# Output product and residual of three batches moved from the middle stage into the closing sets of the first attention

## What was changed

For batches 0 to 2 (groups 0 to 11, `NROW` = 12) the output product and the sum with x are made inside the last four sets of the first attention. Each of these sets carries 12 units of a new kind `y`: a unit is 128 tokens, two matmuls with 256 columns, and a DVE addition out of PSUM onto the rows of x that were loaded; a group is four units. SP loads a group of the attention's output and of x (512 KB each), and stores the summed rows (512 KB) to a new DRAM tensor `rr_d`. The middle stage loads these rows for groups 0 to 11 straight into `rr` and begins with the norm; groups 12 to 15 still go by the product and the sum there. The output weight is now loaded at the beginning of the closing sets.

```diff
+NROW = 12
 def load_stage(eng, kn, layer, wo, x_d):
-    eng.dma_start(kn["wo0"][:], wo)...
-    eng.dma_start(kn["o0"][:], kn["o_d"][0:D, 0:TG]...)...
-    eng.dma_start(kn["x0"][:], x_d[0:TG, :]...)...
+    if layer == 1:
+        ...                                  
+    rows = x_d if layer == 1 else kn["rr_d"]
+    eng.dma_start(kn["x0"][:], rows[0:TG, :]...)...

 # attend_phase
+    NY = N_SET - NX if layer == 0 else 0
+    YS = NROW // NHQ * TT
     def piece_at(S, place):
-        if not 0 <= it < NX or f"{s}{place}" not in places:
+        if not 0 <= it < NX + NY or f"{s}{place}" not in places:
             return None
         u, i = places[f"{s}{place}"]
-        return it * NU + u, i
+        if it < NX:
+            return it * NU + u, i
+        return (NX * NU + (it - NX) * YS + u - 1, i) if 1 <= u <= YS else None
 # SP
+                if kind == "y":
+                    if m == TT - 1:
+                        bg_ev.wait(sp, j)
+                        y_out.done(sp.dma_start(kn["rr_d"][X * TG:(X + 1) * TG, :].rearrange("(t p) d -> p t d", p=P), rows_s[:, X % 2]), X % 2)
+                    return
+            def load_rows(n):
+                b, gq = divmod(n, GB)
+                for u in range(2):
+                    o_out.wait(sp, u, (b + 1) * GB * NHQ // 2 - 1)
+                sp.dma_start(xt_s[:, n % 2], kn["o_d"][b * D:(b + 1) * D, gq * TG:(gq + 1) * TG].rearrange("(c p) t -> p c t", p=P)).then_inc(y_in[n % 2], 16)
+                sp.dma_start(rows_s[:, n % 2], after[1][n * TG:(n + 1) * TG, :].rearrange("(t p) d -> p t d", p=P)).then_inc(y_in[n % 2], 16)
+            def next_rows(j):
+                n, kind, t, *_ = unit(j)
+                if kind == "y" and t == TT - 1 and n + 2 < NROW:
+                    y_out.wait(sp, n % 2, n // 2)
+                    load_rows(n + 2)
+                if layer == 0 and S == NX * NST + 6:
+                    sp.dma_start(kn["wo0"][:], after[0]).then_inc(kn["stage_in"][0][0], 16)
+                    bg_ev.wait(sp, NX * NU - 1)
+                    ...
+                    load_rows(0)
+                    load_rows(1)
 # PE, project
+                    if kind == "y":
+                        it, u = NX + (j - NX * NU) // YS, (j - NX * NU) % YS + 1
+                        pe.wait_ge(y_in[X % 2], 32 * (X // 2 + 1))
...
+                    if kind == "y":
+                        lhs, rhs = xt_s[:, X % 2, i, m * P:(m + 1) * P], kn["wo0"][:, i, :]
 # DVE, evict
+                if kind == "y":
+                    bg_ps.wait(dve, j)
+                    dve.wait_ge(y_in[X % 2], 32 * (X // 2 + 1))
+                    bg_ev.done(dve.tensor_tensor(rows_s[:, X % 2, m], ps[:, bank, cols], rows_s[:, X % 2, m], ALU.add))

 # middle_phase, SP
             def load(g):
+                if g < NROW:
+                    sp.dma_start(rr[g % 2], rows(kn["rr_d"], g)).then_inc(rr_in[g % 2], 16)
+                    return
...
             for i in range(NG + 3):
-                if has(i + 2):
+                if 1 < i + 1 < NROW:
+                    n1.out.wait(sp, i - 1)
+                    load(i + 1)
+                if has(i + 2) and i + 2 >= NROW:
                     r1.wait(sp, (i - 1) * 2 + 1)
                     load(i + 2)
 # PE
-                if has(i):
+                if has(i) and i >= NROW:
                     ...
                         y1.done(token_rows(Y + half, o_s[i % QU], wo, half))
...
                         r1.wait(pe, i * 2 + half)
+                        if i < NROW:
+                            r2.wait(pe, (i - 1) * 2 + half)
                         y2.done(token_rows(Y + half, xt1[:, i % 2], wf, half))
 # DVE
                     for half in range(2):
+                        if i < NROW:
+                            r1.skip(dve)
+                            continue
+                        y1.wait(dve, (i - NROW) * 2 + half)
                         r1.done(dve.tensor_tensor(rr[v][:, halves(half)], ps[:, Y + half]..., xs[i % QU][:, halves(half)], ALU.add))
                     n1.take(dve, i, v, ...)
```

More of the change, by code:

```diff
@@ L73, in done, with skip @@
         ins.then_inc(self.sem, self.unit)
+    def skip(self, eng):
+        eng.sem_inc(self.sem, self.unit)
     def wait(self, eng, item, apart=False):
@@ L641, in load_stage @@
 def load_stage(eng, kn, layer, wo, x_d):
-    eng.dma_start(kn["wo0"][:], wo).then_inc(kn["stage_in"][layer][0], 16)
-    eng.dma_start(kn["o0"][:], kn["o_d"][0:D, 0:TG].rearrange("(c p) t -> p c t", p=P)).then_inc(kn["stage_in"][layer][1], 16)
-    eng.dma_start(kn["x0"][:], x_d[0:TG, :].rearrange("(t p) d -> p t d", p=P)).then_inc(kn["stage_in"][layer][2], 16)
+    if layer == 1:
+        eng.dma_start(kn["wo0"][:], wo).then_inc(kn["stage_in"][layer][0], 16)
+        eng.dma_start(kn["o0"][:], kn["o_d"][0:D, 0:TG].rearrange("(c p) t -> p c t", p=P)).then_inc(kn["stage_in"][layer][1], 16)
+    rows = x_d if layer == 1 else kn["rr_d"]
+    eng.dma_start(kn["x0"][:], rows[0:TG, :].rearrange("(t p) d -> p t d", p=P)).then_inc(kn["stage_in"][layer][2], 16)
 def attend_phase(nc, kn, layer, w, after):
@@ L689, in unit @@
     def unit(j):
+        if j >= NX * NU:
+            it, idx = divmod(j - NX * NU, YS)
+            return it * (YS // TT) + idx // TT, "y", idx % TT, idx % 2, None, P, O0 + (1 if idx < 6 else 0)
         X, u = divmod(j, NU)
@@ L739, in attend_phase @@
             vs = ph.sb("vs", [P, 2, 2, H, VW])
+            rows_s = vs[:].rearrange("p u t h n -> p u (t h n)").rearrange("p u (t d) -> p u t d", d=D)
+            y_in, y_out = [ph.sem(f"y_in{u}") for u in range(2)], ph.stores("y_out", 2)
         ps = kn["ps"]
@@ L813, in _ @@
                 v_out.start(sp)
+                y_out.start(sp)
                 sp.dma_start(g_r[FROWS:FROWS + 3], kn["ones_d"][:, 0:(KU - 1) * TG].rearrange("p (u t) -> p u t", u=KU - 1)).then_inc(ones_in, 16)
@@ L825, in _ @@
             for S in range(N + BACK):
+                if layer == 0 and S == NX * NST + 6:
+                    sp.dma_start(kn["wo0"][:], after[0]).then_inc(kn["stage_in"][0][0], 16)
+                    bg_ev.wait(sp, NX * NU - 1)
+                    for m in range(2):
+                        v_out.wait(sp, m, NX - 1)
+                    load_rows(0)
+                    load_rows(1)
                 if S == N - NST // 2:
+                    if layer == 0:
+                        y_out.wait(sp, 0, 0)
                     for u in range(2):
@@ L843, in _ @@
                     store_unit(unit_at(S - 5))
+                if 7 <= S < N + 7 and unit_at(S - 7) is not None:
+                    next_rows(unit_at(S - 7))
                 if S >= BACK:
@@ L849, in _ @@
                 o_out.wait(sp, u, NG // 2 - 1)
+                if layer == 0:
+                    y_out.wait(sp, u, NROW // 2 - 1)
         @block.tensor
@@ L865, in project @@
                     bg_ev.wait(pe, j - 1)
-                    if j % NU in behind:
-                        o_tr.wait(pe, X * GB + behind[j % NU])
+                    it, u = divmod(j, NU)
+                    if kind == "y":
+                        it, u = NX + (j - NX * NU) // YS, (j - NX * NU) % YS + 1
+                        pe.wait_ge(y_in[X % 2], 32 * (X // 2 + 1))
+                        if j == NX * NU:
+                            pe.wait_ge(kn["stage_in"][0][0], 16)
+                    if u in behind:
+                        o_tr.wait(pe, it * GB + behind[u])
                 if kind == "f":
@@ L875, in project @@
                     cols = slice(half * D, (half + 1) * D)
-                    if kind == "v":
+                    if kind == "y":
+                        lhs, rhs = xt_s[:, X % 2, i, m * P:(m + 1) * P], kn["wo0"][:, i, :]
+                    elif kind == "v":
                         lhs, rhs = xt_s[:, X % 2, i, (2 * m + half) * P:(2 * m + half + 1) * P], wv_s[:, i, :]
@@ L935, in weigh @@
                             bg_ev.wait(pe, X * NU + ahead[g])
+                        elif g in ahead and NX <= X < NX + NY and g != 2:
+                            bg_ev.wait(pe, NX * NU + (X - NX) * YS + min(ahead[g], YS) - 1)
                     for h in range(HQ):
@@ L1356, in middle_phase @@
         ab_in, bias_in, qkv_in, cs_in = (ph.sem(n) for n in ("ab_in", "bias_in", "qkv_in", "cs_in"))
-        wo_in, o0_in, x0_in = kn["stage_in"][0]
-        o_in, x_in = [o0_in] + [ph.sem(f"o_in{i}") for i in range(1, QU)], [x0_in] + [ph.sem(f"x_in{i}") for i in range(1, QU)]
+        wo_in, o0_in, rr0_in = kn["stage_in"][0]
+        o_in, x_in = [o0_in] + [ph.sem(f"o_in{i}") for i in range(1, QU)], [ph.sem(f"x_in{i}") for i in range(QU)]
+        rr_in = [rr0_in, ph.sem("rr_in1")]
         ab_ps, w_ffn, ones_set, fold, flag = (ph.sem(n) for n in ("ab_ps", "w_ffn", "ones_set", "fold", "flag"))
@@ L1370, in middle_phase @@
         cos_s, sin_s = ph.sb("cos", [P, T]), ph.sb("sin", [P, T])
-        o_r, x_r = ph.sb("o", [P, QU - 1, DC, TG]), ph.sb("x", [P, QU - 1, TT, D])
```

(28 more changed lines are left out.)

## What the kernel has to compute

```
out  = softmax_causal(alpha * tanh(q k / beta) + hamming + lattice terms) @ v     # attention 1
x = layernorm(x + out @ out_w.T)                                                   # rr -> x1
x = layernorm(x + x @ (quantized kernel + a b) + bias)                              # rr2 -> x2
x = layernorm(x + rope_attention(x))                                                # attention 2
x = layernorm(x + sigmoid(xr @ W_r) * (relu(xk @ W_k)**2 @ W_v))
```

## Baseline

| what | value |
|---|---|
| time, median of 3 runs | 3969.53 us (3965.41 to 3970.43) |
| time of the profiled execution | 3965.71 us |
| its span | 3963.6 us |
| PE busy | 3669.5 us (93%) |
| ACT busy | 3494.0 us (88%) |
| DVE busy | 2505.3 us (63%) |
| POOL busy | 622.7 us (16%) |
| last products of the first attention (trace) | 2178.80 us |
| first output product of the middle stage (trace) | 2187.39 us |
| last of the 16 groups' x1 and x2 normalised (trace) | 2546.2 us |

### Profiler output for the unedited kernel

One profiled execution on the slowest core, in us unless ns is written; L12 is line 12 of the kernel. 1 busy time (PEld: TensorE's weight loads), 2 busy tenths in 40 slices (PEclk: granted clock), 3 DMA queues, 4 the chain that ended last, 5 costly groups with the idle time before them and its releaser, 6 DMA issues. The chain is left out here.

```text
span 3963.6 us, 62599 instructions
## 1 busy us (share of the span) xinstructions
PE 3669.5 (93%) x22200; PEld 1461.7 (37%) x22200; DVE 2505.3 (63%) x4392; ACT 3494.0 (88%) x2970; POOL 622.7 (16%) x658
## 2 busy tenths in 40 slices
PE   6799999999999999999898799879999999999897
PEld 2233333333333333323222566522222222222576
DVE  5688888888888888888877477623232323232576
ACT  2799999999999999999999466579999999999566
POOL 3112211221112111200000255500000000000232
PEclk9899999999999999999999899989999999999999
DMA  5322222222322222121111577622221212121331
GB/s 168 109 77 66 87 78 85 65 80 78 93 74 63 86 88 73 55 79 48 59 41 29 154 189 194 160 76 85 61 85 62 85 61 85 62 81 57 106 99 51
DMA packets 274758, 340.52 MB, mean 86 GB/s; under 512 B 40148, under 2 KB 207927, under 8 KB 274173
## 3 DMA queue, kind: packets, MB, share of 16 engines
q1 hardware_dynamic: 274432, 336.38, 28.8%
HBM read 207.97 MB, written 128.25 MB: 85 GB/s over the span
## 5 line engine op out<-in xcount | busy, mean ns | idle before, releaser
L1059 DVE SCALAR_TENSOR_TENSOR att_prob<-att_tanh,alpha,ps 128x512 f32<-128x512 f32 x2176 | 1514.3, 740 | 387.5 <-ACT att_tanh L979 192.3
L979 ACT ACTIVATE att_tanh<-ps,rbeta 128x2048 f32<-128x2048 f32 x544 | 1085.0, 1994 | 66.0 <-PE ps L904 62.0
L985 ACT ACTIVATE att_prob<-ps 128x1024 f32<-128x1024 f32 x1088 | 1054.4, 1021 | 20.9 <-PE ps L904 4.8
L990 ACT ACTIVATE att_prob<-att_prob 128x2048 f32<-128x2048 f32 x544 | 1054.2, 1938 | 11.0 <-DVE att_prob L1059 10.4
L937 PE MATMUL ps<-att_prob,att_v 128*32 128x512 f32 (+3 forms) x8064 | 911.4, 535 | 1.9 <-ACT att_prob L990 1.9
L904 PE MATMUL ps<-att_q,att_k 99*128 99x512 bf16 (+5 forms) x2816 | 624.0, 342 | 12.6 <-ACT att_tanh L979 7.9
L1042 DVE TENSOR_TENSOR att_prob<-att_prob,keep 128x512 f32<-128x512 f32 (+1 forms) x320 | 187.4, 586 | 575.6 <-ACT att_prob L985 574.5
L914 PE MATMUL ps<-att_f,att_g 75*128 75x512 bf16 (+3 forms) x1408 | 423.4, 346 | 43.1 <-DVE att_prob L1059 35.8
L904 PEld LDWEIGHTS ps<-att_q,att_k 96*128 96x128 bf16 (+1 forms) x2816 | 229.3, 97 | 442.8 <-ACT att_prob L985 230.6
L904 PE MATMUL ps<-q,att_k 99*128 99x512 bf16 (+5 forms) x1216 | 292.5, 357 | 6.4 <-ACT att_tanh L979 3.8
L914 PEld LDWEIGHTS ps<-att_f,att_g 75*128 75x128 bf16 x1408 | 124.9, 97 | 440.4 <-DVE att_prob L1059 416.0
(11 more groups left out here) (187 smaller groups left out, 3733.3 us busy)
## 6 DMA issues: line engine op xcount, KB each, us to landing
att_v<-v_ones SPq DMA_DIRECT2D x106, 256.0 KB
att_k<-k_parts SPq DMA_DIRECT2D x106, 192.0 KB
o_t<-att_on SPq DMA_DIRECT2D x512, 32.0 KB, 1.8
v_ones<-mid_vs SPq DMA_DIRECT2D x64, 256.0 KB, 3.3
att_q<-q_parts SPq DMA_DIRECT2D x84, 192.0 KB
att_k<-k_parts SPq DMA_DIRECT2D x106, 128.0 KB
v_ones<-att_vs SPq DMA_DIRECT2D x96, 128.0 KB, 2.7
q_parts<-mid_parts SPq DMA_DIRECT2D x128, 96.0 KB, 1.9
```

The source lines that it names most:

```text
L979: th.done(act.activation(tanh_s[:, S % 2], ps[:, QK0:QK0 + HQ], ACT.Tanh, scale=kn["rbeta"][:, 0:1]))
L985: pr.done(act.activation(prob[:, S % R, 2 * pair:2 * pair + 2], ps[:, bank:bank + 2], ACT.Exp, scale=float(HD) ** -0.5))
L990: pr.done(act.activation(prob[:, (S - 1) % R], prob[:, (S - 1) % R], ACT.Exp))
L1059: sc.done(dve.scalar_tensor_tensor(prob[:, S % R, h], tanh_s[:, S % 2, h], kn["alpha"][:, 0:1], ps[:, E0 + h % 2], ALU.mult, ALU.add))
```

## On the chip

Run time went up by 0.51%.

The changed kernel takes 3986.67 us (median of 5 runs, 3985.9 to 3989.49), the kernel before 3970.21 us (5 runs, 3965.41 to 3970.43): a ratio of 1.0051, 95% interval 1.004 to 1.0062. The profiled executions took 3986.67 and 3965.71 us, with spans of 3984.6 and 3963.6 us. Runs of the kernel before fall near 3965.7 or near 3970.7 us; its profiled one is of the lower kind, so the difference of the two traces, 21.0 us, is larger than that of the medians, 16.5 us.

A forecast was written before the change was run, and what follows sets the result against it. It took ScalarE to bound the closing sets of the first attention, and TensorE not to close the middle turns. Closing sets, start and middle turns summed as 3969.5 + 12 - 4 - 2 = 3975.5, rounded to 3975 us; range 3958 to 3990.

The forecast's parts named there:

- ScalarE sets the pace of the closing sets of the first attention: First attention's four closing sets: ScalarE is the limit, and the added units lengthen them by 10 to 14 us.
- The cut from there to 2.5 to 3.5 us a set: Closing sets: background work costs some 5 us a set, taken as 2.5 to 3.5 us without the features.
- The output product is not on the loop that closes a middle turn: Middle stage: the removed product runs beside VectorE work, so most of 43 us turns into TensorE idle time.
- The start of the middle stage gives 4 us: First middle turn: its 6.51 us product is on the path, partly hidden by weight preparation; 4 us back.
- The middle turns give 0 to 4 us: Twelve middle turns without the output product: each gains 0 to 0.3 us, 0 to 4 us together.
- The term should have been +14, not -2: Middle turns' entry in the forecast sum: -2 us, from a claimed gain of 0 to 4 us.
- The rival: Middle turns: idle TensorE gets a lower clock while attention pays 14 us; about 3992 us; slower overall had chance 0.37.
- The way to faster: Middle turns: removed TensorE work shortens each by 1.5 us or more; about 3955 us; over 0.2% faster had chance 0.22.

## Looking back

### Why the prediction failed: the removed work had kept the clock up

The main cause of the slower time, in two parts: the four closing sets of the first attention grow by 12.5 us, because the added products make TensorE the engine that sets their step; and the middle stage, relieved of twelve output products, does not get shorter but longer, by 14.2 us over its fifteen turns, because TensorE now idles 3.5 us at a stretch in nine of them, is granted half its clock for some microseconds after that, and does products at half speed that lie on the path. Only the start of the middle stage gives something back, 4.1 us. In a run with products that nobody reads put into the idle time, the clock stayed at 1.00, ten turns took 220.4 us in place of 235.7, and the kernel took 3974.45 us in place of 3986.67.

Point by point:

- **ScalarE sets the pace of the closing sets of the first attention, and the added matmuls and sums will slow them by 10 to 14 us, as such work does in the earlier sets.** Right, and right in size. To the first load of the middle stage the traces differ by 12.47 us; the added work with the old middle stage gave 3980.36 us, 11.3 over before. It was worked out from sets that already carried products of the same form: 3.80 us a step with them, 3.64 without, which is 5.4 us a set of 34 steps. The cut from there to 2.5 to 3.5 us a set was a guess with no row behind it, so the close fit to the measured 3.1 us a set is partly luck. That TensorE is the reason, and not the VectorE additions or the 97 GB/s of traffic, is shown by the run with one of the two matmuls of each added unit left out and all sums and transfers kept: the delay fell from 12.5 to 2.3 us.
- **The output product is not on the loop that closes a middle turn, so removing 43 us of it gives almost nothing.** Right for the piece in which the product stood: from the FFN product to the application of the second norm it is 10.58 us with and without it. For the rest of the loop it is not shown, because that part was never seen without the product and at full clock throughout.
- **The start of the middle stage gives 4 us: the first output product, 6.51 us, is gone, and the weight preparation behind it hides a part.** Right in size: 12.54 against 16.61 us, 4.07 us, in the changed kernel and in the one with the middle change alone. What hides the rest was only in part the weight preparation: in the changed kernel its matmuls are done at 2203.06 us, while VectorE clears a tile for 3.47 us until 2204.4 and only then comes to the weight's sum and, at 2204.93, to the statistics of the first norm.
- **The middle turns give 0 to 4 us.** This is the step that failed. It counted idle time of TensorE as free. The clock did not stay where it was in the kernel before: in a turn of the changed kernel the granted clock was 0.52 and 0.50 in the six microseconds after the gap, the transposes behind the gap took 1.97 us in place of 1.09 and the value products 3.78 in place of 1.99, and ScalarE had to wait for these. Ten turns took 14.85 us more. The term should have been +14, not -2. From the profiled execution of the kernel before the stretches add up: 3965.7 + 12.5 (closing sets) - 4.1 (start of the middle stage) + 14.2 (its fifteen turns) - 1.6 (rest of the program) = 3986.7 us.
- **The rival: an idle TensorE is granted a lower clock, about 3992 us.** This was named, with its mechanism, and is what happened; its figure leaves about 12.5 us for the turns (3992 - 3969.5 - 14 + 4), for which no working was given, and they took 14.2. It lay outside the range, and nothing of it went into the sum. The kernel before held evidence for it: its first middle turns, where the pipeline is still filling and TensorE waits several microseconds at a time, have the FFN products at 6.00 and 6.43 us where later ones take 3.62 (rows below). The range up to 3990 held the measured 3986.67 by its width alone, as the terms of the sum reach no further than 3969.5 + 14 - 4 = 3979.5; the forecast of a kernel about as fast as before did not come true.
- **The way to faster: the removed work shortens a turn by 1.5 us or more, about 3955 us.** It did not happen; the turns grew. The figure does not follow from its terms either: 3969.5 + 12 - 4 - 12 x 1.5 = 3959.5 us.

The timeline of the first two middle turns of the kernel before:

```profile
2205.48 6.00 PE L1464 MATMUL ps<-mid_wf,mid_xt 128*128 128x256 f32 x16 [0.73 <-issue]
...
2217.03 1.97 PE L1472 MATMUL ps<-ident,mid_x 128*128 128x128 f32 x8 [2.09 <-ACT mid_x L1333]
...
2222.46 1.97 PE L1472 MATMUL ps<-ident,mid_x 128*128 128x128 f32 x8 [3.47 <-ACT mid_x L1333]
...
2225.12 6.43 PE L1464 MATMUL ps<-mid_wf,mid_xt 128*128 128x256 f32 x16 [0.69 <-ACT mid_xt L1573]
```

The transposes after waits of 2.09 and 3.47 us take 1.97 us there, just as those after the 3.50 us of the changed kernel do.

The Trainium skill says in "TensorE: Matmul & The Clock Gate", Part 1, that the gate goes by how busy the array has been recently, and that waits between bursts of matmuls can put it back to half rate again and again. The trace agrees: full clock through the waits of 0.65 and 0.70 us of the kernel before, half clock after the wait of 3.50 us of the changed one.

What stays open: what a middle turn would take without the output product and at full clock, which no run shows; and why the single runs of the kernel before spread over 5 us, which makes the difference of the traces, 21.0 us, larger than that of the medians, 16.5 us.

### What to carry to other kernels

Before taking work off TensorE in a stage, look at what closes its turn. If that is a chain through VectorE and ScalarE, the freed time is idle time, and if it comes in one piece ahead of products on the chain, these may run at the lower clock: here 3.62 us less work in a turn made it 1.5 us longer on the average. A second check is where the work goes. In the closing sets of the kernel before ScalarE was busy for 100% of a stretch of 400 us and TensorE for 91%, which leaves (400.00 - 362.03) / 110 = 0.35 us in each of its 110 steps. The two added matmuls, 0.70 and 0.60 us in one step of the changed kernel, more than fill it; with one of them left out the closing sets grew by 2.3 us in all and not by 12.5.

### What the runs showed of the hardware that was not expected

- The busy share of a stage does not show such a loss of clock: TensorE was busy for 84% of the time in the middle turns without the output product (20.19 of 24 us between 2280 and 2304), yet the granted clock averaged 0.86, and the wait before it fell was 3.50 us. In the kernel before, with waits of 0.65 and 0.70 us, it stayed at 1.00.
- The same wait of 3.50 us cost different amounts: the turns with it took 22.44 to 24.13 us, as the stretch at half clock fell on different products.
- Matmuls whose result nothing uses, 3.62 us of them in each of ten turns, shortened the kernel by 12.2 us.
